# A graph network on one core: the edge plan counts by compares and matmuls, and the first rows of x are loaded inside it

### What is the reference?

```python
x = x + _L0_gnn_ref(_layernorm(x, axis=-1), src, dst, W1, al1, ar1, b1, W2, al2, ar2, b2)
...
z = (x @ W).reshape(num_nodes, heads, d)
el = jnp.einsum('nhd,hd->nh', z, a_l)
er = jnp.einsum('nhd,hd->nh', z, a_r)
e = el[src] + er[dst]
e = jnp.where(e > 0, e, NEG_SLOPE * e)
m = jax.ops.segment_max(e, dst, num_segments=num_nodes)
ex = jnp.exp(e - m[dst])
s = jax.ops.segment_sum(ex, dst, num_segments=num_nodes)
alpha = ex / s[dst]
out = jax.ops.segment_sum(z[src] * alpha[:, :, None], dst, num_segments=num_nodes)
```

### What does the change do?

The count below each block is no longer summed by VectorE. VectorE writes the compare of block b alone (0 or 1, bf16) into one of four buffers, and TensorE multiplies it with a matrix of bf16 marks, two matmuls of 425 columns for each b, all adding into one bank of PSUM. A mark in column FIRST - b and one in column SECOND - b place the count of b in partitions b and 63 + b; the sum over the 425 columns is one reduce, and two matmuls with the identity move the bounds to their old places. There are 49 compares where there were 48. ScalarE issues the loads of all of x in 8 DMAs, as soon as the edges have landed, into the end of the arena (the 12,642 columns there are no longer zeroed). In the plan's last block, VectorE takes the 49 bn_stats while it waits for the gathers, and after the gathers the moments, the attention columns and the reciprocal; W1 and the attention vectors are loaded there too. `gat1_tables` is left with `dense_tiles`. A branch for unsorted edges, not taken with these inputs, gets its first rows from `total` (not shown).

```diff
@@ -179,7 +181,11 @@
     disorder = scratch(1)
     less = [core.work[:, n * (EC // 2):(n + 1) * (EC // 2)].bitcast(BF16) for n in range(4)]
     pad = scratch(2 * PADC, I32)
-    below = scratch(NB + 1)
+    HALF = EC // 2
+    FIRST, SECOND = NB, NB + 63
+    marks = scratch((NB + P) // 2 + 1, BF16)
+    total = scratch(1)
+    xs = core.arena[:, AGG0:AGG0 + NB * D]
     bound, bound_i = scratch(2), scratch(2, I32)
     place_key, key, rank, size, first_step = scratch(1), scratch(1), scratch(1), scratch(1), scratch(1)
     key_diag, smaller = scratch(NB), scratch(NB)
...
@@ -219,14 +226,16 @@
             nc.gpsimd.memset(pad[:, 0:PADC], PAD_DST).then_inc(pad_set, 1)
             nc.gpsimd.memset(pad[:, PADC:], 0).then_inc(pad_set, 1)
-            nc.gpsimd.memset(core.arena[:, AGG0:ARENA], 0.0)
             nc.gpsimd.iota(k_idx, pattern=[[1, SK]], base=0, channel_multiplier=0,
                            allow_small_or_imprecise_dtypes=True)
         @block.vector
         def _(dve):
-            nc.vector.memset(below[:, 0:1], 0.0)
-            nc.vector.memset(below[:, NB:NB + 1], float(EC))
+            nc.vector.memset(core.arena[:, AGG0 + LAST_X * D:ARENA], 0.0).then_inc(tail_zeroed, 1)
+            nc.vector.memset(marks, 0.0)
+            dve.drain()
+            nc.vector.memset(marks[:, FIRST:FIRST + 1], 1.0)
+            nc.vector.memset(marks[:, SECOND:SECOND + 1], 1.0).then_inc(marks_set, 1)
             nc.vector.tensor_scalar(place_key[0:NB, :], core.part[0:NB, :], float(NB - 1), float(1 << 20), ALU.is_ge, ALU.mult)
             dve.drain()
             nc.vector.tensor_tensor(place_key[0:NB, :], place_key[0:NB, :], core.part[0:NB, :], ALU.add)
@@ -234,11 +243,11 @@
             nc.vector.tensor_single_scalar(blk_i[0:EP, :], e_dst[0:EP, :], P.bit_length() - 1, ALU.arith_shift_right)
             dve.drain()
             nc.vector.tensor_copy(blk[0:EP, :], blk_i[0:EP, :])
-            for b in range(1, NB):
-                if b % 4 == 1:
-                    dve.drain()
-                nc.vector.tensor_scalar(less[b % 4][0:EP, :], blk[0:EP, :], float(b), 0.0, ALU.is_lt, ALU.add,
-                                        accum_out=below[0:EP, b:b + 1])
+            dve.drain()
+            for b in range(1, NB + 1):
+
+                ge(dve, less_summed, b - 4)
+                nc.vector.tensor_scalar(less[b % 4][0:EP, :], blk[0:EP, :], float(b), None, ALU.is_lt).then_inc(less_set, 1)
             dve.wait_ge(next_in, 16)
             nc.vector.tensor_single_scalar(next_i[0:EP, :], e_next[0:EP, :], P.bit_length() - 1, ALU.arith_shift_right)
             dve.drain()
@@ -247,12 +256,33 @@
             nc.vector.tensor_reduce(disorder[0:EP, :], next_i[0:EP, :], AX.X, ALU.max)
             dve.drain()
             nc.vector.memset(bound, 0.0).then_inc(counted, 1)
+            dve.wait_ge(less_summed, NB)
+            nc.vector.tensor_reduce(total, core.bank(2, HALF), AX.X, ALU.add).then_inc(total_set, 1)
+
+        @block.scalar
+        def _(act):
+            act.wait_ge(tail_zeroed, 1)
+            act.wait_ge(edges_in, 32)
+            for q in range(0, NB - 1, CH):
+                n = min(CH, NB - 1 - q)
+                act.dma_start(xs[:, q * D:(q + n) * D].rearrange("p (b n) -> p b n", b=n),
+                              x[q * P:(q + n) * P, :].rearrange("(b p) n -> p b n", p=P)).then_inc(core.x_in, 16)
+            act.dma_start(xs[0:TAIL, LAST_X * D:NB * D], x[LAST_X * P:N, :]).then_inc(core.x_in, 16)
         @block.tensor
         def _(pe):
+            pe.wait_ge(marks_set, 1)
+            for b in range(1, NB + 1):
+                pe.wait_ge(less_set, b)
+                for a in range(2):
+                    last = nc.tensor.matmul(core.bank(2, HALF), marks[0:EP, FIRST - b:FIRST - b + P],
+                                            less[b % 4][0:EP, a * HALF:(a + 1) * HALF],
+                                            start=(b == 1 and a == 0), stop=(b == NB and a == 1))
+                last.then_inc(less_summed, 1)
             pe.wait_ge(counted, 1)
-            nc.tensor.matmul(core.bank(0, 1)[0:NB, :], below[0:EP, 0:NB], core.ones[0:EP, 0:1], start=True, stop=True)
-            nc.tensor.matmul(core.bank(1, 1)[0:NB, :], below[0:EP, 1:NB + 1], core.ones[0:EP, 0:1], start=True, stop=True)
+            pe.wait_ge(total_set, 1)
+            nc.tensor.matmul(core.bank(0, 1)[0:NB, :], core.ident[:, 0:NB], total, start=True, stop=True)
+            nc.tensor.matmul(core.bank(1, 1)[0:NB, :], core.ident[:, 64:64 + NB], total, start=True, stop=True)
             nc.tensor.matmul(core.bank(3, 1)[0:1, :], disorder[0:EP, :], core.ones[0:EP, 0:1], start=True, stop=True)
...
@@ -374,6 +405,9 @@
             dve.wait_ge(turned, 1)
             nc.vector.tensor_copy(tile_i[:, 0:TC], t_ps).then_inc(tiles_set, 1)
             nc.vector.tensor_scalar(blk_off[:, 0:TC], b_ps, float(P), None, ALU.mult)
+            dve.wait_ge(core.x_in, 16 * (-(-(NB - 1) // CH) + 1))
+            for b in range(NB):
+                row_stats(nc, core, b, xs[:, b * D:(b + 1) * D])
             dve.wait_ge(rows_in, 32 * TC)
             nc.vector.tensor_copy(f_src, g_src)
             nc.vector.tensor_copy(f_dst, g_dst)
@@ -383,19 +417,30 @@
                                         blk_off[:, c:c + 1], None, ALU.subtract)
             dve.drain()
             nc.vector.tensor_copy(b_dst, f_dst).then_inc(shifted, 1)
+            moments_math(nc, core, dve, moments_set)
+            nc.vector.memset(gat1_rows(core), 1.0)
+            attention_columns(nc, core, dve, H1, gat1_weights(core), w_in)
+            dve.wait_ge(rooted, 1)
+            nc.vector.reciprocal(core.moments[:, :, 2:3], core.moments[:, :, 1:2])
             dve.wait_ge(flipped, 1)
             nc.vector.tensor_copy(core.step_idx[:], core.psum[:, 2 * 512:2 * 512 + SK])
             nc.vector.tensor_copy(core.step_dst[:], core.psum[:, 4 * 512:4 * 512 + SK])
+        @block.scalar
+        def _(act):
+            act.wait_ge(moments_set, 1)
+            nc.scalar.activation(core.moments[:, :, 1:2], core.moments[:, :, 2:3], ACT.Sqrt).then_inc(rooted, 1)
+
         @block.sync
         def _(sp):
+            load_attention(core, sp, w1, (al1, ar1), gat1_weights(core), w_in)
             sp.wait_ge(shifted, 1)
             sp.dma_start(core.dl_rows.rearrange("(c p) e -> p c e", p=P),
                          b_dst.rearrange("p (c e) -> p c e", e=P)).then_inc(kept, 16)
             sp.wait_ge(kept, 16)
-def bucket_edges(nc, core, src_rows, dst_rows, below):
+def bucket_edges(nc, core, src_rows, dst_rows, total):
     ROWS = -(-E // P)
@@ -662,6 +710,22 @@
     return nc.vector.bn_stats(core.moments[:, bass.ds(b, 1), 3:9].rearrange("p o n -> p (o n)"), rows)
+def moments_math(nc, core, dve, moments_set):
+
+    m = core.moments
+    half_diff = m[:, :, 9:10]
+    dve.drain()
+    nc.vector.tensor_tensor(m[:, :, 0:1], m[:, :, 4:5], m[:, :, 7:8], ALU.add)
+    nc.vector.tensor_tensor(half_diff, m[:, :, 4:5], m[:, :, 7:8], ALU.subtract)
+    nc.vector.tensor_tensor(m[:, :, 1:2], m[:, :, 5:6], m[:, :, 8:9], ALU.add)
+    dve.drain()
+    nc.vector.tensor_scalar(m[:, :, 0:1], m[:, :, 0:1], 0.5, None, ALU.mult)
+    nc.vector.scalar_tensor_tensor(half_diff, half_diff, 0.25, half_diff, ALU.mult, ALU.mult)
+    nc.vector.tensor_scalar(m[:, :, 1:2], m[:, :, 1:2], 1.0 / D, EPS, ALU.mult, ALU.add)
+    dve.drain()
+    nc.vector.tensor_tensor(m[:, :, 2:3], m[:, :, 1:2], half_diff, ALU.add).then_inc(moments_set, 1)
+
+
 def finish_moments(nc, core, name):
     with ExitStack() as st:
@@ -702,23 +755,20 @@
     return bass.ds(b * width + base, n or width)
-def gat1_tables(nc, core, x, w1, al1, ar1, table):
-
-    xs = core.arena[:, 0:NB * D]
-    wk = core.hot[:, 0:2, 0:D + 2 * H1]
-    rows = core.work[:, 8 * D:8 * D + 4 * ROW1].rearrange("p (r n) -> p r n", r=4)
-    add_attention_columns(nc, core, w1, (al1, ar1), H1, wk)
-    with nc.Block() as block:
-        @block.vector
-        def _(dve):
-            nc.vector.memset(xs[:, (NB - 1) * D:NB * D], 0.0)
-            nc.vector.memset(rows, 1.0)
-
-    def load(sp, s, r):
-        n = TAIL if isinstance(s, int) and s == NB - 1 else P
-        return sp.dma_start(xs[0:n, cols(s, D)], x[bass.ds(s * P, n), :])
-
-    row_moments(nc, core, "x0", (), lambda s: xs[:, cols(s, D)], load)
+def gat1_weights(core):
+
+    return core.hot[:, 0:2, 0:D + 2 * H1]
+
+
+def gat1_rows(core):
+
+    return core.work[:, 8 * D:8 * D + 4 * ROW1].rearrange("p (r n) -> p r n", r=4)
+
+
+def gat1_tables(nc, core, table):
+
+    wk, rows = gat1_weights(core), gat1_rows(core)
+    xs = core.arena[:, AGG0:AGG0 + NB * D]
     def prepare(dve, s, tile):
         return normalized(nc, core, tile, xs[:, cols(s, D)], s)
@@ -736,30 +786,44 @@
     dense_tiles(nc, "g1", core, [wk[:, 0], wk[:, 1]], D + 2 * H1, prepare, finish, store)
+def attention_vectors(core):
+
+    return core.work[:, 0:2 * D].rearrange("p (v n) -> p v n", v=2)
+
+
```

(67 more changed lines are left out.)

### Where does the old version spend its time?

How to read it: one execution, slowest core, us unless ns; L and a number is a source line. 1 busy time by engine, 2 the same in 40 slices (tenths; PEclk the granted TensorE clock), 3 DMA queues, 4 the chain that set the end, 5 groups by cost and what they waited for, 6 DMA issues and landing times. The chain is left out here.

```text
span 5609.0 us, 87549 instructions
## 1 busy us (share of the span) xinstructions
PE 3712.5 (66%) x18941; PEld 2608.7 (47%) x18941; DVE 3882.2 (69%) x11130; ACT 2112.2 (38%) x6995; POOL 3497.9 (62%) x3698
## 2 busy tenths in 40 slices
PE   1567766666757666767398666666667566666657
PEld 0355555555434444444246444444455444444445
DVE  5589999999768888888686655555553455555556
ACT  0299999999346666666131000000003000000004
POOL 1177777777077777776330577777771777777762
PEclk9889999999879999999698878878877777778789
DMA  1344444444144444444303433333332333333332
GB/s 40 107 126 125 127 126 126 128 126 126 58 129 132 132 132 132 132 131 118 97 0 90 135 106 105 105 105 105 105 105 73 105 105 105 105 105 104 105 90 95
DMA packets 286473, 602.78 MB, mean 107 GB/s; under 512 B 71335, under 2 KB 144357, under 8 KB 286390
## 3 DMA queue, kind: packets, MB, share of 16 engines
q0 software_dynamic: 169600, 466.20, 29.8%
q1 hardware_dynamic: 99654, 120.05, 7.1%
q10 hardware_dynamic: 17136, 15.63, 0.8%
HBM read 555.40 MB, written 46.21 MB: 107 GB/s over the span
## 5 line engine op out<-in xcount | busy, mean ns | idle before, releaser
L901 POOL DMA_INDIRECT work<-rows_gat,idx_ring x1760 | 1667.6, 948 | 870.5 <-issue 511.5
L1789 POOL DMA_INDIRECT work<-rows_gin,gin_idx x1764 | 1671.6, 948 | 796.9 <-issue 674.4
L1907 PE MATMUL psum<-work,hot 128*128 128x257 f32 (+1 forms) x3528 | 1261.0, 521 | 799.3 <-DMA work<-rows_gin,gin_idx 377.8
L1848 DVE SCALAR_TENSOR_TENSOR arena<-arena,step_same,psum 128x257 f32 (+1 forms) x1764 | 849.7, 482 | 951.6 <-PE psum L1907 738.1
L1907 PEld LDWEIGHTS psum<-work,hot 128*128 128x128 f32 x3528 | 884.2, 265 | 1144.1 <-issue 566.7
L1104 PE MATMUL psum<-arena,hot 128*128 128x258 f32 (+1 forms) x3520 | 1070.8, 431 | 247.3 <-DVE arena L963 187.6
L963 DVE SCALAR_TENSOR_TENSOR arena<-arena,psum 128x129 f32 (+1 forms) x2640 | 953.5, 390 | 124.6 <-PE psum L1104 53.4
L1153 ACT ACTIVATE arena<-hot,arena 128x128 f32<-128x128 f32 x2640 | 793.6, 387 | 475.0 <-DVE arena L933 435.6
L1176 ACT ACTIVATE arena<-work,arena 128x129 f32<-128x129 f32 (+1 forms) x2640 | 891.8, 425 | 11.1
L1104 PEld LDWEIGHTS psum<-arena,hot 128*128 128x128 f32 x3520 | 642.6, 206 | 543.3 <-DVE arena L963 317.3
L1089 PE MATMUL psum<-ident,arena 128*128 128x128 f32 x2640 | 436.7, 312 | 398.9 <-DVE arena L977 253.5
(11 more groups left out here) (294 smaller groups left out, 3550.2 us busy)
## 6 DMA issues: line engine op xcount, KB each, us to landing
arena<-dl_rows SPq DMA_DIRECT2D x220, 256.0 KB, 3.4
work<-rows_gin,gin_idx POOLq DMA_INDIRECT x1764, 2.8
work<-rows_gat,idx_ring POOLq DMA_INDIRECT x1760
rows_gat<-work SPq DMA_DIRECT2D x49, 130.0 KB, 1.9
rows_gat<-work SPq DMA_DIRECT2D x49, 129.0 KB, 2.1
rows_gin<-arena ACTq DMA_DIRECT2D x49, 128.5 KB, 3.5
x_rows<-arena ACTq DMA_DIRECT2D x49, 128.0 KB, 2.3
work<-x_rows SPq DMA_DIRECT2D x49, 128.0 KB, 3.6
```

The costliest lines, as they stand in the source:

```text
L901: nc.gpsimd.indirect_dma_start(ring[:, c, j], None, table, bass.IndirectOffsetOnAxis(ap=idx_ring[:, c, j:j + 1], axis=0)).then_inc(rows_in ...
L1789: nc.gpsimd.indirect_dma_start(ring[:, c, j], None, table, bass.IndirectOffsetOnAxis(ap=idx_ring[:, c, j:j + 1], axis=0)).then_inc(rows_in ...
L1848: nc.vector.scalar_tensor_tensor(own, own, same[:, j:j + 1], sums(j), ALU.mult, ALU.add)\
L1907: nc.tensor.matmul(sums(j), pick[:, c % 2, j], ring[:, c, j], start=True, stop=True)\
```

### How fast was the old version?

| what | us |
|---|---|
| time, median of 3 runs (lowest, highest) | 5615.62 (5609.02, 5624.4) |
| the profiled execution: its own time / its span | 5610.85 / 5609.0 |
| edge destinations and sources landed, VectorE starts on them | 10.66 |
| dst_rows and src_rows written, shifted load `e_next` issued | 23.21 |
| indirect gathers of the plan on GpSimd | 93.23 to 110.6 |
| attention columns on VectorE (after a wait of 5.95 for the DMAs) | 126.84 to 130.7 |
| bn_stats of the rows of x, fed by 49 loads (212 GB/s over the stretch) | 135.27 to 162.6 |
| mean over the whole span: PE / DVE / ACT / POOL busy | 66% / 69% / 38% / 62% |
| granted TensorE clock: span / 0 to 210 us / 210 to 330 us | 0.861 / 1.00 / 0.77 |

### What happened to the run time?

The kernel now needs 0.69% more time.

The change made the kernel slower: 5651.82 us (median of 5 runs, 5648.16 to 5661.47) against 5613.36 us before (median of 5), a ratio of 1.0069 with a 95% interval of 1.0054 to 1.0084. The profiled execution has a span of 5659.5 us, against 5609.0.

What follows compares the result with a forecast made beforehand. VectorE was taken as the count's limit, in serial stages ahead of the first dense tile, with edge passes unchanged. Savings of 24 us (count) and 40 us (statistics and attention) summed to 64 us, giving 5552 us, range 5530 to 5573.

Steps and rivals of the forecast that it cites:

- the forecast of the gain ahead of the loop: Stages ahead of the first dense tile: 24 us from the count and 40 us from statistics and attention, 64 us saved.
- The count: Ahead of the first dense tile: VectorE's 48 passes, 47.0 us busy, give way to compares without a sum; 24 us saved.
- The count's end at 42: End of the count on TensorE: at 42 us instead of 65.5.
- The shifted load: Load queued behind the traffic of x: may hold the order check up a little; no size given.
- The statistics in the wait for the gathers and the attention columns behind them: Before the first dense tile: 17 us of bn_stats fit VectorE's 19.68 us idle; tile at 125.5 instead of 165.49, 40 saved.
- a forecast of 4: After the gathers: moments, memset, attention columns and reciprocal, some 7 us, make the copy of step_idx slip about 4 us.
- a sum of 64: Whole kernel: 24 us from the count plus 40 us from statistics and attention, 64 us saved, giving 5552.
- What leaves the stages ahead leaves the end, as long as the edge passes take as long as before: Stages ahead follow one another, so their 64 us saved shorten the kernel if the edge passes keep their time.
- The strongest way to the other side: TensorE's granted clock falls earlier or further; stages behind lose 1.5% of 5,300 us, 78 us: 5630; slower given 0.01.
- The chance of 0.96 for a faster kernel: Whole kernel: faster 0.96, within 0.3% 0.03, slower 0.01.

### Why was the prediction wrong?

The prediction was 5552 us, faster; the kernel took 5651.82, slower. The main cause: the change took 66 instructions out of VectorE's program ahead of the loop of the first edge pass, and at its new place part of that loop's code was loaded again at each of its 25 jumps back (125 packets more in the instruction queue). The waits for it are 70.0 of the 108.1 us that this pass lost; the other 35 or so are turns at a lower TensorE clock, whose cause is open. With 66 idle instructions put in front, and nothing else altered, both losses were gone and the kernel took 5551.3 us, 1.05% less than before. This bears out the forecast of the gain ahead of the loop; that the time comes within 1 us of 5552 is partly luck, as the gain in that comparison is 44 to 74 us by its interval.

1. *The count: 24 us saved, VectorE's 48 summing passes replaced by compares that TensorE paces.* Right. The step behind the count began at 40.06 instead of 66.42, 26.4 us earlier. The count's end at 42 rests on a pace of the bf16 matmuls that the author put ahead of the change and that no run shows; what the kernel after showed in its place is that a compare lasted 0.38 us, the pairs of matmuls took 0.71 us each at first and 0.37 us later, both at a granted clock of 1.00, and the 49 pairs lasted 20.95 us. The shifted load held VectorE up by 2.76 us, as feared.

2. *The statistics in the wait for the gathers and the attention columns behind them: 40 us saved.* Right. 49 bn_stats took 16.10 us, and the gathers still ended last, by 3.72 us. From the end of that wait to the copy of step_idx it took 10.28 us (85.42 to 95.70), where it had been 6.76 (112.04 to 118.80): a slip of 3.5 us for a forecast of 4. In all, the first dense tile came 67.1 us earlier, for a sum of 64. The tables behind it took 88.3 instead of 86.2 us, so that 65.0 us reached the edge pass.

3. *What leaves the stages ahead leaves the end, as long as the edge passes take as long as before.* This is the step that failed: the edge passes were put at nothing, as their code is untouched. The first edge pass took 108.1 us more. 70.0 of these are waits of 2.8 us on average, one at each of the 25 jumps back to the loop's head, while 125 more packets of instructions were loaded (1.47 MB in place of 0.46), 5 for each jump. The profile shows nothing that these waits end with; that VectorE waits there for its own next instruction follows from the packets and from the idle instructions that remove both. The kernel before, with 190 idle instructions in front that put its loop where the kernel after has it, 256 places on, showed the same 25 waits (70.1 us) and 183 packets for 56, and took 5687.62 us, 71 us more than the 5616.94 us of before in the same comparison. A shift by 256 in the kernel after changed nothing (5657.47 us, 25 waits, 182 packets). So the place of the loop's code decides, and not the change's work; a move from 919 to 1175 keeps the fault and one from 919 to 985 removes it. No other places were tried, and why the loop loses time at 919 and 1175 and not at 985 is not shown. That the kernel before stood at a good place was luck too.

4. *The strongest way to the other side was given as TensorE's granted clock falling earlier because TensorE works in the plan, 5630 us.* The direction and nearly the size came true, but not by this way. The clock did fall within the plan, to 0.51 from 34 to 98 us where it had been 1.00, and it was as low with the count alone on TensorE (0.52 from 42 to 140 us) and 1.00 from 66 to 123 us with the count back on VectorE. What that can have cost is small: the tables behind the plan took 2.1 us more. The clock of the first edge pass also fell, to 0.86 from 0.92, but with the plan's matmuls all in place and the loop moved back it was 0.93, and with the loop at the bad place and the count on VectorE again, without those matmuls, it was 0.85. The turns of the loop alternate between a higher and a lower clock in every kernel (before, 40.8 us at 1.00 and 44.6 us at 0.81); with the waits a slow turn takes 3.2 us more than a fast one (47.7 against 44.5). After the change 15 of 24 turns were slow, and 5 of 24 in the kernel before at the same place; these ten are some 35 of the 108 us. They come only where the loop's waits and the loads and statistics inside the plan meet; why is not settled.

The chance of 0.96 for a faster kernel rested on the stage that was changed. The row that would have warned is the count of instructions on VectorE and the length of the loop's body, which a change in front of a loop moves without touching.

### What carries over to other kernels?

Any edit in front of a hot loop moves the loop's code. For a loop with a long body (the one with the fault has 302 instructions; that of the second edge pass, 231, had no such wait in any run, and nothing between was measured), look after each change for two marks: "issue" waits at the first line of the body, as many as there are jumps back, and more packets in the instruction queue. Before a change is called useless, undo its shift with as many idle instructions in an idle stretch: here 66 of them turned a loss of 0.7% into a gain of 1.05%. The baseline can be the lucky one as well: the unchanged kernel lost 1.3% by 190 idle instructions alone.

Judging parts of a change by undoing them is confounded in the same way: the count alone shifts this loop by 53 places and the loads alone by 13, so each part was run with the loop's place held.

### What did the runs show of the hardware?

Where the instruction queue carried 5 packets more for each jump back, VectorE waited 2.8 us at a jump (70.0 us in 25 waits), and these waits came back nearly unchanged in four other kernels with the loop 256 places on (70.0, 70.1, 71.1 and 69.7 us). Neither of the two kernels with the loop's end at 985 had one.

In this loop most turns took one of two courses at the same instructions (224 matmul records a turn): in the kernel before, without the waits, 40.8 us at a granted clock of 1.00 or 44.6 us at 0.81 to 0.89 (27.74 us busy at 1.00, 34.56 at 0.81), in the kernel after, with them, 44.7 us at 0.96 or 47.7 us at 0.82 (28.86 or 34.33 us busy).

Ninety-eight bf16 matmuls in the plan, 20.95 us busy at a granted clock of 1.00, were followed by 64 us at 0.51, in which TensorE was busy for 18.04 us; without them the same 64 us ran at 1.00, with 14.82 us busy.
